# Causal self attention by chunks of four heads: four row groups for the scores, four output partition groups for the value products

## The chip, the cores and the metric

The kernel runs on one core of a Trainium2 chip. The metric is the device time of one launch in microseconds (us), taken as the median over runs. The core has a matrix engine (TensorE, PE in the profile, its weight loads as PEld), VectorE (DVE), ScalarE (ACT), GpSimd (POOL) and a queue for transfers (SyncE, SP). TensorE multiplies a stationary operand (the weights) by a moving one and writes to PSUM, eight banks of 512 f32 columns on 128 partitions; VectorE and ScalarE empty the banks.

## The reference

Four blocks act in turn on x, 8 batches of 224 tokens of 512 features, each added to x behind a layer norm and times tanh of a gate: a gated cross attention with a state-space filter, a causal self attention with a feed-forward, a second cross attention, and a quantized feed-forward. The change touches the attention of the second block:

```python
def attn(x, qkv_w, o_w):                       # H = 16 heads of hd = 32
    b, s, d = x.shape
    hd = d // H
    qkv = (x @ qkv_w.T).reshape(b, s, 3, H, hd).transpose(2, 0, 3, 1, 4)
    q, k, v = (qkv[0], qkv[1], qkv[2])
    a = jnp.einsum('bhqd,bhkd->bhqk', q, k) * hd ** (-0.5)
    mask = jnp.triu(jnp.ones((s, s), dtype=bool), 1)
    a = jax.nn.softmax(jnp.where(mask, -1000000000.0, a), axis=-1)
    out = jnp.einsum('bhqk,bhkd->bhqd', a, v).transpose(0, 2, 1, 3).reshape(b, s, d)
    return out @ o_w.T
...
x = x + attn(rmsnorm(x, n1_w), qkv_w, o_w)
x = x + moe(rmsnorm(x, n2_w), gate_w, up_w, down_w)
```

`moe` is here silu(x @ up) @ down (2048 hidden features), scaled for each token by a sum of gate weights. All of it is in f32.

## The kernel before

The program has five stages with a barrier behind each. Each engine has its own instruction stream, written by hand, and semaphores join them; what an engine does next is the order of the calls in its own `b_step`. The second block is the stage whose functions begin with `b_`.

It runs over `it` = 0 to 8: in iteration `it` each engine does the attention of batch `it` (the front) and the feed-forward of batch `it - 1` (the back), so the first has no back and the last no front. A batch has TB = 2 tiles of TP = 112 tokens, S = 224. `b_front1` transposes the normed tokens (L1553) and makes queries and keys (L1564) into `qkT`: chunk c of four holds heads 4c to 4c + 3, each on 32 partitions. `b_values` (L1573) makes the values with tokens on partitions.

The heads are then taken in four groups. Group q has the heads 4c + q, c = 0 to 3, so all its operands lie on partitions 32q to 32q + 31. On TensorE, `b_scores` (L1587) computes scores of the group, 112x112 for the first tile and 112x224 for the second, into three banks; `b_turn_p` (L1597) transposes twelve 112x112 blocks of exponentials into three banks; `b_av` (L1610, L1612) multiplies with the turned probabilities as weights and 32 columns of values moving, into bank 6 (first tile) and 7 (second), all 16 heads beside each other. Between them stand two of the eight `up` blocks of the feed-forward (L1625, 16 matmuls of 128x224 a group). Behind the groups come `b_down` of tile 0 (L1636), the last group's products, `b_down` of tile 1, the transposes of the divided attention output `Ob` (L1680), and the output projection (L1687).

VectorE adds the mask and takes the minimum of each head's row of negated scores (L2152, to `Sq`, `nmin`), copies the turned blocks to `PTq` (L2163), and in `b_norm` takes the reciprocals of the 32 sums (L2207) and multiplies (L2209). ScalarE takes exponentials with their sums `den` (L1156), evacuates `up` with Silu (L1113, the helper `from_bank`), and evacuates `Ob` turned to `oTs`. Exp and Silu need different tables, and each change loads one (ACT_TABLE_LOAD).

Banks 4 and 5 are handed out in the order of the list `BA`, banks 0 to 3 in that of `BD` (`ba_free`, `bd_free`): the n-th use of a set waits until the use that had the same bank before is emptied (`ba_emptied`, `bd_emptied`). In `BD` the three banks of a group's scores and the three of the turned probabilities of the group before alternate.

## Time and profile before

| | us |
|---|---|
| median of 3 runs | 3372.2 |
| range of the runs | 3366.64 to 3372.97 |
| span of the profiled execution, first to last instruction | 3369.8 |
| TensorE busy in it | 2895.5 |
| VectorE busy | 1542.0 |
| ScalarE busy | 1134.9 |
| GpSimd busy | 705.4 |

### The profile page before, as it was taken

How to read it: one execution, taken by the hardware profiler on the slowest of the kernel's cores; microseconds unless marked ns; L12 is line 12 of the kernel's file. 1: busy time of each engine (PE TensorE's matmuls, PEld its weight loads, DVE VectorE, ACT ScalarE, POOL GpSimd, SP SyncE). 2: the span in 40 equal slices, each digit the busy share in tenths (PEclk: the TensorE clock that was granted, in tenths of full speed). 3: DMA queues.
4: the chain of work that ended last, by engine and by line, in shares of the span. 5: the costliest groups of instructions: out<-in, count | busy, mean ns of one | idle time of the engine just before them, and what ended most of it. 6: DMA issues, size and time to landing. Idle time of an engine off the chain costs nothing.

```text
span 3369.8 us, 37590 instructions
## 1 busy us (share of the span) xinstructions
PE 2895.5 (86%) x11940; PEld 1805.0 (54%) x11940; DVE 1542.0 (46%) x3299; ACT 1134.9 (34%) x2132; POOL 705.4 (21%) x551
## 2 busy tenths in 40 slices
PE   5466777777679999889999999998999999999885
PEld 2443433333334444368667876775566666666542
DVE  7849999999711011122223222221333444333566
ACT  1014433433321221024323442331444444444452
POOL 2414656556541112210000000000022200000002
PEclk9557888888789999969999999999999999999898
DMA  4000000010130000110000000001111000000001
GB/s 148 0 30 29 29 29 29 29 35 8 63 116 6 6 9 11 58 50 1 1 0 0 0 0 0 0 0 59 52 50 44 6 15 15 15 15 0 0 0 44
DMA packets 39648, 84.43 MB, mean 25 GB/s; under 512 B 3848, under 2 KB 14728, under 8 KB 38520
## 3 DMA queue, kind: packets, MB, share of 16 engines
q1 hardware_dynamic: 39544, 83.21, 7.3%
q8 instruction: 45, 0.74, 0.1%
q14 instruction: 59, 0.48, 0.0%
HBM read 79.53 MB, written 3.67 MB: 25 GB/s over the span
## 4 chain that ended last, share of the span: by engine, by line
PE 67%; issue 15%; DVE 13%; ACT 2%; POOL 1%; DVEq 1%; DMA 1%; SPq 0%; POOLq 0%; ACTq 0%
PE psum L1523 7%; PE psum L1636 7%; PE psum L1625 6%; PE psum L1510 6%; PE psum L1786 5%; PE psum L1718 5%; PE psum L1774 4%; PE psum L1739 4%; PE psum L1706 3%; PE psum L1564 3%; DVE arena L1890 3%; PE psum L1587 2%; PE psum L1687 2%; PE psum L1573 2%; PE psum L1612 2%
## 5 line engine op out<-in xcount | busy, mean ns | idle before, releaser
L2290 DVE CUSTOM_DVE_ANT_0 arena<-psum,arena 112x750 f32<-112x750 f32 x128 | 120.3, 940 | 423.2 <-PE psum L1786 422.0
L1113 ACT ACTIVATE arena<-psum 128x448 f32<-128x448 f32 (+3 forms) x176 | 74.6, 447 | 474.8 <-PE psum L1680 277.1
L1523 PE MATMUL psum<-arena 128*112 128x512 f32 x512 | 224.0, 598 | 0.7 <-ACT arena L1088 0.7
L1636 PE MATMUL psum<-arena 128*112 128x512 f32 x512 | 223.2, 594 | 0.6 <-ACT arena L1113 0.6
L949 ACT ACTIVATE arena<-psum 112x512 f32<-112x512 f32 (+4 forms) x192 | 101.1, 560 | 310.0 <-PE psum L1448 97.6
L1625 PE MATMUL psum<-arena 128*128 128x224 f32 x1024 | 203.2, 357 | 0.0
L1625 PEld LDWEIGHTS psum<-arena 128*128 128x128 f32 x1024 | 192.8, 191 | 8.5 <-issue 8.2
L1510 PE MATMUL psum<-arena 128*128 128x448 f32 x512 | 193.2, 539 | 0.8 <-ACT arena L1080 0.8
L2105 DVE TENSOR_TENSOR arena<-psum,X 112x512 f32<-112x512 f32 x16 | 11.1, 692 | 378.4 <-PE psum L1523 378.4
L1786 PE MATMUL psum<-arena 64*112 64x375 f32 x512 | 181.7, 497 | 0.6 <-ACT arena L1222 0.6
L860 POOL TENSOR_TENSOR arena<-mvt 112x2 f32<-112x2 f32 x8 | 1.6, 195 | 833.4 <-DVE mvt L2223 833.4
L2029 DVE MATCH_REPLACE8 arena<-arena 112x750 f32<-112x750 f32 x192 | 176.0, 924 | 0.0
L2027 DVE MAX8 arena<-arena 112x8 f32<-112x750 f32 x192 | 170.4, 930 | 3.0 <-DVE arena L2057 1.5
L1718 PE MATMUL psum<-arena 125*64 125x112 f32 x1536 | 171.8, 263 | 0.0
L1272 ACT ACTIVATE arena<-arena 112x750 f32<-112x750 f32 x128 | 117.9, 921 | 148.7 <-DVE arena L2290 147.0
L1439 PE MATMUL psum<-arena 128*112 128x512 f32 x384 | 166.8, 594 | 0.4 <-ACT arena L949 0.4
L1523 PEld LDWEIGHTS psum<-arena 128*112 128x112 f32 x512 | 91.0, 178 | 131.7 <-issue 130.3
L1636 PEld LDWEIGHTS psum<-arena 128*112 128x112 f32 x512 | 89.5, 177 | 122.5 <-issue 121.5
L1718 PEld LDWEIGHTS psum<-arena 125*64 125x64 f32 x1536 | 146.0, 136 | 12.9
L1222 ACT ACTIVATE arena<-psum 128x375 f32<-128x375 f32 (+2 forms) x144 | 76.2, 534 | 224.5 <-PE psum L1739 94.5
L1510 PEld LDWEIGHTS psum<-arena 128*128 128x128 f32 x512 | 97.2, 190 | 96.3 <-issue 95.2
L1228 ACT ACTIVATE arena<-arena 112x750 f32<-112x750 f32 x128 | 117.7, 920 | 38.0 <-DVE arena L2261 38.0
(261 smaller groups left out, 5426.8 us busy)
## 6 DMA issues: line engine op xcount, KB each, us to landing
arena<-in_ctxT SPq DMA_DIRECT2D x16, 1125.0 KB, 5.5
arena<-in_ctx SPq DMA_DIRECT2D x8, 1125.0 KB
arena<-in_L_xattn_W SPq DMA_DIRECT2D x1, 4096.0 KB, 12.4
arena<-in_L_ffn_up_wT SPq DMA_DIRECT2D x1, 4096.0 KB, 12.4
arena<-in_L_ffn_down_wT SPq DMA_DIRECT2D x1, 4096.0 KB, 13.2
X<-in_x SPq DMA_DIRECT2D x4, 896.0 KB, 9.4
arena<-in_L_xattn_W SPq DMA_DIRECT2D x1, 3584.0 KB, 12.5
arena<-in_x SPq DMA_DIRECT2D x16, 224.0 KB, 2.5
```

Source lines behind the costliest of these rows:

```text
L1439: mm = pe.matmul(psum[0:TP, bank, :], cT[:, k, t * TP:(t + 1) * TP], wvf[:, k, j * D:(j + 1) * D], start=k == 0, stop=k == KV - 1)
L1510: mm = pe.matmul(psum[:, k % 4, 0:TQ * TP], w1[:, c, k * 128:(k + 1) * 128], hT[:, c, :], start=c == 0, stop=c == KD - 1)
L1523: mm = pe.matmul(psum[0:TP, 4 + t % 2, :], gT[:, k, t * TP:(t + 1) * TP], w2[:, k, :], start=k == 0, stop=k == KH - 1)
L1625: mm = pe.matmul(psum[:, bank, j * S:(j + 1) * S], wup[:, k, m * 128:(m + 1) * 128], hTb[:, k, :], start=k == 0, stop=k == KD - 1)
L1636: mm = pe.matmul(psum[0:TP, bank, :], gTb[:, k, t * TP:(t + 1) * TP], wd0[:, k, :], start=k == 0, stop=k == KH - 1)
L1718: mm = pe.matmul(psum[rows:rows + DH1, 7, at:at + TP], vc[:, c, heads], PTc[:, u % 2, c, :], start=c == 0, stop=c == GC - 1)
L1739: mm = pe.matmul(psum[:, bank, 0:GH], wk1[:, k, m * 128:(m + 1) * 128], cxTc[:, k, g * GH:(g + 1) * GH], start=k == 0, stop=k == KV - 1)
L1774: mm = pe.matmul(psum[0:GP, bank, :], cxTc[:, k, i * GP:(i + 1) * GP], wv1[:, k, :], start=k == 0, stop=k == KV - 1)
L1786: mm = pe.matmul(psum[0:TP, 2 * (u % 2) + g, 0:GH], qTc[rows, h // 2, t * TP:(t + 1) * TP], kTc[rows, h // 2, g * GH:(g + 1) * GH], start= ...
L2027: ins = V.max(m, S2[:, i, :])
L2029: ins = V.match_replace(S2[:, i, :], m, S2[:, i, :], TAKEN)
L2290: V.tensor_tensor_reduce(Pc[:, u % 4, :].rearrange("p (g m) -> p g m", g=2), psum[0:TP, 2 * (u % 2):2 * (u % 2) + 2, 0:GH], maskc.rearrang ...
```

## The change

The heads are now taken by chunk: chunk c has heads 4c to 4c + 3, on the four groups of 32 partitions.

- Scores: the four heads of a chunk go to four banks, one for each head (both tiles of tokens in one bank), and successive matmuls use successive row groups. All four banks are taken before the first matmul, and VectorE frees them in one step behind all eight minima.
- Value products: the values are the weights (32 columns), the turned probabilities move (224 and 112 columns), and the four heads write partitions 0, 32, 64, 96 onward of bank 6 or 7, in turn by chunk. The result is features by tokens, already turned.
- Division: `b_sum` takes, on VectorE, reciprocals of a chunk's 8 sums, each repeated 32 times (112x256, `rdenb`); `b_weights` transposes them on TensorE (two transposes, a bank of `BA`), ScalarE copies them to `Rbb`, and `b_normal` multiplies the product by them on VectorE into `oTs`.
- `b_norm`, `Ob` and its transposes and their evacuation are gone; `oTs` no longer shares memory with `gTb`, so ScalarE's first `up` evacuation doesn't wait for the output projection.
- Exponentials keep their number and shape; they are taken head by head.

The core of the diff (the orders of calls on TensorE and VectorE at its end):

```diff
-        oTs = gTb[:, 0:KD, :]
...
-        Ob = rb(TP, TB, D)
+        oTs = rb(128, KD, S)
+        Rbb = rb(128, S)
+        rdenb = rb(TP, 2, 8, DHS)
         nmin = rb(TP, 32)
-        den = rb(TP, TB, HS)
-        rden = rb(TP, TB, HS)
+        den = rb(TP, 32)
...
+        def b_ups():
+            o = []
+            for c in range(4):
+                o += named(("up", 8))[2 * c:2 * c + 2] + [("r", c - 2)] * (c >= 2)
+            return o
+        B_TAIL = [("r", 2), ("r", 3)]
...
+        def chunks(down):
+            o = [("s", (0, i)) for i in range(4)]
+            for c in range(1, 4):
+                o += [("s", (c, i)) for i in range(4)] + [("p", (c - 1, i)) for i in range(3)]
...
+            def b_weights(it, c):
+
+                past(act, b_["oT_done"], it * 4 + c)
+                from_bank(it, ("r", c), Rbb, lambda v: v[:, 0:S])
...
-            def b_scores(it, q):
-                if q == 0:
+            def b_scores(it, c):
+                if c == 0:
                     pe.wait_ge(b_["ba_emptied"], BA.at(it, ("qk", 3)))
-                rows = slice(32 * q, 32 * q + 32)
+                banks = [bd_free(it, ("s", (c, q))) for q in range(4)]
+                for t in range(TB):
+                    w = TP * (t + 1)
+                    for q in range(4):
+                        rows = slice(32 * q, 32 * q + 32)
+                        mm = pe.matmul(psum[0:TP, banks[q], t * TP:t * TP + w], qkT[rows, c, 0, t * TP:(t + 1) * TP],
+                                       qkT[rows, c, 1, 0:w], start=True, stop=True)
+                        if t:
+                            mm.then_inc(b_["bd_full"], 1)
+
+            def b_turn_p(it, c):
+                pe.wait_ge(b_["exp_b"], it * 32 + (8 * c + 8))
                 for g in range(3):
-                    bank = bd_free(it, ("s", (q, g)))
-                    for c in (range(4) if g == 0 else range(2 * g - 2, 2 * g)):
-                        t = int(g > 0)
-                        w = TP * (t + 1)
-                        at = c * TP if g == 0 else (c % 2) * w
-                        mm = pe.matmul(psum[0:TP, bank, at:at + w], qkT[rows, c, 0, t * TP:(t + 1) * TP],
-                                       qkT[rows, c, 1, 0:w], start=True, stop=True)
-                    mm.then_inc(b_["bd_full"], 1)
-
-            def b_turn_p(it, q):
-                pe.wait_ge(b_["exp_b"], it * 32 + (8 * q + 8))
-                for g in range(3):
-                    bank = bd_free(it, ("p", (q, g)))
-                    for i in range(4):
-                        at = (4 * g + i) * TP
-                        mm = pe.transpose(psum[0:TP, bank, i * TP:(i + 1) * TP], Sq[:, q % 2, at:at + TP],
+                    bank = bd_free(it, ("p", (c, g)))
+                    for q in range(4):
+                        at = (3 * q + g) * TP
+                        mm = pe.transpose(psum[0:TP, bank, q * TP:(q + 1) * TP], Sq[:, c % 2, at:at + TP],
                                           ident[0:TP, 0:TP])
                     mm.then_inc(b_["bd_full"], 1)
 
-            def b_av(it, q):
-                pe.wait_ge(b_["bd_emptied"], BD.at(it, ("p", (q, 2))))
-                if q == 0:
+            def b_av(it, c):
+                pe.wait_ge(b_["bd_emptied"], BD.at(it, ("p", (c, 2))))
+                if c == 0:
                     pe.wait_ge(b_["ba_emptied"], BA.at(it, ("v", 1)))
-                    if not first(it):
-                        pe.wait_ge(b_["av_emptied"], it * 3)
-                for c in range(4):
-                    h = 4 * c + q
-                    heads = slice(h * DHS, (h + 1) * DHS)
-                    pe.matmul(psum[0:TP, 6, heads], PTq[:, q % 2, c, :], vb[:, 0, heads], start=True, stop=True)
-                    for k in range(2):
-                        mm = pe.matmul(psum[0:TP, 7, heads], PTq[:, q % 2, 4 + 2 * c + k, :], vb[:, k, heads],
-                                       start=k == 0, stop=k == 1)
+                past(pe, b_["oT_done"], it * 4 + (c - 1))
+                for k in range(TB):
+                    for q in range(4):
+                        h = 4 * c + q
+                        mm = pe.matmul(psum[32 * q:32 * q + 32, 6 + c % 2, k * TP:S],
+                                       vb[:, k, h * DHS:(h + 1) * DHS],
+                                       PTq[:, c % 2, 3 * q + 2 * k:3 * q + 2, :] if k == 0 else
+                                       PTq[:, c % 2, 3 * q + 2, :], start=k == 0, stop=k == TB - 1)
                 mm.then_inc(b_["pt_done"], 1)
...
+            def b_weights(it, c):
+
+                pe.wait_ge(b_["rden_ready"], it * 4 + (c + 1))
+                bank = ba_free(it, ("r", c))
+                for t in range(TB):
+                    mm = pe.transpose(psum[:, bank, t * TP:(t + 1) * TP],
+                                      rdenb[:, c % 2, 4 * t:4 * t + 4, :].rearrange("p a d -> p (a d)"),
+                                      ident[0:TP, 0:TP])
+                mm.then_inc(b_["ba_full"], 1)
...
+                        if c >= 2:
+                            b_av(it, c - 2)
+                            b_weights(it, c - 2)
+                        if c >= 1:
+                            b_turn_p(it, c - 1)
                 if has_front(it):
                     b_turn_p(it, 3)
                     b_av(it, 2)
+                    b_weights(it, 2)
                 if has_back(it):
                     b_down(it, 0)
                 if has_front(it):
                     b_av(it, 3)
+                    b_weights(it, 3)
                 if has_back(it):
                     b_down(it, 1)
                 if has_front(it):
-                    for t in range(TB):
-                        bank = ba_free(it, ("oT", t))
-                        pe.wait_ge(b_["av_emptied"], it * 3 + (2 + t))
-                        for k in range(KD):
-                            mm = pe.transpose(psum[:, bank, k * TP:(k + 1) * TP], Ob[:, t, k * 128:(k + 1) * 128],
-                                              ident[0:TP, 0:TP])
-                        mm.then_inc(b_["ba_full"], 1)
+                    pe.wait_ge(b_["oT_done"], it * 4 + 4)
...
+                for q in range(4):
+                    name = ("s", (c, q))
+                    dve.wait_ge(b_["bd_full"], BD.at(it, name))
+                    dve.sem_inc(on["dve"], 1)
+                    for t in range(TB):
+                        n, w = 8 * c + 4 * t + q, TP * (t + 1)
+                        at, to = t * TP, (3 * q + t) * TP
+                        V.tensor_tensor_reduce(Sq[:, c % 2, to:to + w], psum[0:TP, BD.bank(it, name), at:at + w],
+                                               cm[t], 1.0, FAR, ALU.add, ALU.min, nmin[:, n:n + 1]
+                                               ).then_inc(b_["s_min"], 1)
+                dve.wait_ge(b_["s_min"], it * 32 + (8 * c + 8))
+                dve.sem_inc(b_["bd_emptied"], 4)
...
+            def b_sum(it, c):
+
+                dve.wait_ge(b_["exp_b"], it * 32 + (8 * c + 8))
+                V.reciprocal(rdenb[:, c % 2], den[:, 8 * c:8 * c + 8].unsqueeze(2).to_broadcast([TP, 8, DHS])
+                             ).then_inc(b_["rden_ready"], 1)
+
+            def b_normal(it, c):
+
+                dve.wait_ge(b_["pt_done"], it * 4 + (c + 1))
+                dve.wait_ge(b_["ba_emptied"], BA.at(it, ("r", c)))
+                V.tensor_tensor(oTs[:, c, :], psum[:, 6 + c % 2, 0:S], Rbb, ALU.mult).then_inc(b_["oT_done"], 1)
...
+                        if c == 3:
+                            b_normal(it, 0)
+                        if c >= 1:
+                            b_turned(it, c - 1)
+                            b_sum(it, c - 1)
                 if has_front(it):
+                    b_normal(it, 1)
                     b_turned(it, 3)
+                    b_sum(it, 3)
+                    b_normal(it, 2)
                 if has_back(it):
                     b_down(it, 0)
                 if has_front(it):
-                    b_norm(it)
+                    b_normal(it, 3)
```

TensorE, where the second group's `up` blocks end and the third group's scores begin, in the first full iteration; before (L1597 turns exponentials, L1587 is scores; `b_bd_emptied` is a freed bank, `b_exp_b` the exponentials):

```order
L1597 MATMUL psum<-ident,arena 112x112 [waits b_bd_emptied,b_exp_b]
L1597 MATMUL psum<-ident,arena 112x112 x3
L1597 MATMUL psum<-ident,arena 112x112 [waits b_bd_emptied]
L1597 MATMUL psum<-ident,arena 112x112 x3
L1597 MATMUL psum<-ident,arena 112x112 [waits b_bd_emptied]
L1597 MATMUL psum<-ident,arena 112x112 x3
L1587 MATMUL psum<-arena 112x112 [waits b_bd_emptied]
L1587 MATMUL psum<-arena 112x112 x3
L1587 MATMUL psum<-arena 112x224 [waits b_bd_emptied]
L1587 MATMUL psum<-arena 112x224
L1587 MATMUL psum<-arena 112x224 [waits b_bd_emptied]
L1587 MATMUL psum<-arena 112x224
```

And now (L1600 turns, L1589 is scores):

```order
L1600 MATMUL psum<-ident,arena 112x112 [waits b_bd_emptied,b_exp_b]
L1600 MATMUL psum<-ident,arena 112x112 x3
L1600 MATMUL psum<-ident,arena 112x112 [waits b_bd_emptied]
L1600 MATMUL psum<-ident,arena 112x112 x3
L1600 MATMUL psum<-ident,arena 112x112 [waits b_bd_emptied]
L1600 MATMUL psum<-ident,arena 112x112 x3
L1589 MATMUL psum<-arena 112x112 [waits b_bd_emptied]
L1589 MATMUL psum<-arena 112x112 x3
L1589 MATMUL psum<-arena 112x224 x4
L1637 MATMUL psum<-arena 128x224 [waits b_ba_emptied]
L1637 MATMUL psum<-arena 128x224 x7
```

The scores waited for their banks one by one, in three places; now one wait stands ahead of all of them.

VectorE, behind the fourth group's minima, in the same iteration; before (L2163 copies turned blocks, L2191 to L2197 finish a tile of `down`, L2207 and L2209 are `b_norm`):

```order
L2163 COPY arena<-psum 112x448 [waits b_s_min,b_pt_done,b_bd_full]
L2163 COPY arena<-psum 112x448 [waits b_bd_full] x2
L2163 COPY arena<-psum 112x448 [waits b_pt_done,b_bd_full]
L2163 COPY arena<-psum 112x448 [waits b_bd_full] x2
L2191 SCALAR_TENSOR_TENSOR arena<-psum,arena 112x512 [waits b_bd_full]
L2194 SCALAR_TENSOR_TENSOR X<-arena,gates,X 112x512 [waits b_down_done]
L2195 BN_STATS bn<-X 112x6 [waits b_down_done]
L2196 BN_AGGR mvt<-bn 112x2 [waits b_down_done]
L2197 COPY mv<-mvt 112x2 [waits b_down_done]
L2207 RECIPROCAL arena<-arena 112x32 [waits b_down_done,b_ba_full,b_pt_done,b_exp_b]
L2209 TENSOR_TENSOR arena<-psum,arena 112x512 [waits b_av_emptied] x2
```

And now (L2181 is `b_normal`, L2167 the copies, L2174 `b_sum`, L2208 begins `down`):

```order
L2181 TENSOR_TENSOR arena<-psum,arena 128x224 [waits b_s_min,b_ba_emptied,b_pt_done]
L2167 COPY arena<-psum 112x4x112 [waits b_pt_done,b_bd_full]
L2167 COPY arena<-psum 112x4x112 [waits b_bd_full] x2
L2174 RECIPROCAL arena<-arena 112x256 [waits b_exp_b]
L2181 TENSOR_TENSOR arena<-psum,arena 128x224 [waits b_ba_emptied,b_pt_done]
L2167 COPY arena<-psum 112x4x112 [waits b_pt_done,b_bd_full]
L2167 COPY arena<-psum 112x4x112 [waits b_bd_full] x2
L2174 RECIPROCAL arena<-arena 112x256 [waits b_exp_b]
L2181 TENSOR_TENSOR arena<-psum,arena 128x224 [waits b_ba_emptied,b_pt_done]
L2208 SCALAR_TENSOR_TENSOR arena<-psum,arena 112x512 [waits b_bd_full]
```

The one small reciprocal behind `down` became one of 256 columns for each chunk ahead of it, with the multiplies between the copies.

## Rows read from the trace of the kernel before

**Rows 1.** The page: span, then busy time, share and instructions of each engine.

```profile
span 3369.8 us, 37590 instructions
...
PE 2895.5 (86%) x11940; PEld 1805.0 (54%) x11940; DVE 1542.0 (46%) x3299; ACT 1134.9 (34%) x2132; POOL 705.4 (21%) x551
```

**Rows 2.** Windows: start and end, length, busy per engine, TensorE clock, DMA share, GB/s.

```profile
1443.00:1526.00 83.00, 76.34 (x330) 61.97 (x331) 21.73 (x85) 27.46 (x91) 0.78 (x4) 0.67 0.06 24
...
1744.00:1853.00 109.00, 107.32 (x536) 79.65 (x536) 27.56 (x104) 41.10 (x112) 1.32 (x4) 1.00 0.00 0
```

**Rows 3.** Timeline of TensorE, one full iteration: start us, busy us, line, tiles, rows.

```profile
1893.02 1.32 PE L1597 MATMUL psum<-ident,arena 112*112 112x112 f32 x12
1894.26 2.55 PE L1587 MATMUL psum<-arena 32*112 32x112 f32 x16
1896.74 6.32 PE L1625 MATMUL psum<-arena 128*128 128x224 f32 x32
1902.90 0.29 PE L1610 MATMUL psum<-arena 112*112 112x32 f32 x2
...
1905.19 1.34 PE L1597 MATMUL psum<-ident,arena 112*112 112x112 f32 x12
...
1917.39 2.50 PE L1597 MATMUL psum<-ident,arena 112*112 112x112 f32 x24
...
1922.21 13.97 PE L1636 MATMUL psum<-arena 128*112 128x512 f32 x32
1936.01 0.29 PE L1610 MATMUL psum<-arena 112*112 112x32 f32 x2
...
1952.11 0.93 PE L1680 MATMUL psum<-ident,arena 112*128 112x112 f32 x8
1953.29 7.12 PE L1687 MATMUL psum<-arena 128*112 128x512 f32 x16 [0.25 <-ACT arena L1113]
```

**Rows 4.** The same timeline in stage three: scores (L1786), value products (L1718).

```profile
2589.60 1.53 PE L1786 MATMUL psum<-arena 64*112 64x375 f32 x8
...
2606.70 1.51 PE L1786 MATMUL psum<-arena 64*112 64x375 f32 x4
...
2656.43 1.38 PE L1718 MATMUL psum<-arena 125*64 125x112 f32 x12
...
2658.57 2.22 PE L1718 MATMUL psum<-arena 125*64 125x112 f32 x24
```

**Rows 5.** VectorE by form in the full iteration: count, busy us, mean ns.

```profile
L2163 DVE COPY arena<-psum 112x448 f32<-112x448 f32 x12 | 6.7, 617 | 19.5 <-PE psum L1597 19.5
...
L2152 DVE CUSTOM_DVE_ANT_0 arena<-psum,arena 112x224 f32<-112x224 f32 x16 | 5.6, 389 | 2.9 <-DVE arena L2152 2.9
...
L2152 DVE CUSTOM_DVE_ANT_0 arena<-psum,arena 112x112 f32<-112x112 f32 x16 | 3.8, 275 | 3.9 <-PE psum L1587 3.4 <-DVE arena L2173 0.4
```

**Rows 6.** Timeline of VectorE in the full iteration: the copies after the first transposes.

```profile
1893.70 1.69 DVE L2163 COPY arena<-psum 112x448 f32<-112x448 f32 x3 [5.00 <-PE psum L1597]
```

**Rows 7.** Reciprocals of the whole span, by form: count, busy us, mean ns.

```profile
L1931 DVE RECIPROCAL arena<-arena 128x256 f32<-128x256 f32 x1 | 1.8, 1753 | 0.0
...
L2207 DVE RECIPROCAL arena<-arena 112x32 f32<-112x32 f32 x8 | 2.8, 353 | 11.8 <-PE psum L1612 8.4 <-DVE mv L2197 3.4
```

**Rows 8.** Timeline of ScalarE, exponentials of the fourth group, then `up` 6.

```profile
1908.01 0.39 ACT L1156 ACTIVATE arena<-arena 112x112 f32<-112x112 f32 x1 [3.06 <-DVE arena L2152]
...
1911.58 1.28 ACT L1113 ACT_TABLE_LOAD   x1
1912.87 0.54 ACT L1113 ACTIVATE arena<-psum 128x448 f32<-128x448 f32 x1
```

**Rows 9.** Timeline of TensorE, opening iteration: first scores, first output projection.

```profile
1469.65 4.94 PE L1587 MATMUL psum<-arena 32*112 32x112 f32 x32
...
1515.27 8.36 PE L1687 MATMUL psum<-arena 128*112 128x512 f32 x16
```

**Rows 10.** Windows, ten microseconds of the opening iteration.

```profile
1500.00:1510.00 10.00, 10.00 (x57) 10.00 (x55) 3.26 (x6) 0.00 (x0) 0.00 (x0) 0.50 0.00 0
```

115 lines of the change are left out of this document (36 added, 79 removed).

## The prediction

> **What bounds the kernel now.** I began with the page: the span is 3369.8 us and TensorE is busy in 86% of it [rows 1]. The diff touches one stage, the causal attention with its feed-forward, so I next cut the span into stretches of its iterations. It has one opening iteration (batch 0 alone, some 80 us), seven full ones of 109 us each (attention of batch `it`, feed-forward of batch `it - 1`), and a closing one without attention. In a full iteration TensorE is busy 107 of 109 us, at the full granted clock of 1.00, while VectorE has 28 us of work and ScalarE 41 [rows 2]. So a full iteration lasts as long as TensorE's queue, and a saving there is worth its length until another engine comes late. The timeline of TensorE in the iteration that starts at 1853 us gives the terms [rows 3]; what the reader should read there is the distance from one start to the next, since matmuls overlap and their busy times count the overlap twice.
>
> The opening iteration is different. TensorE is busy there too, but at a granted clock of 0.50, the lower of its two levels (1.2 GHz) [rows 10], when only scores, transposes and value products were in its queue.
>
> **Scores.** The work is the same 64 rows in the trace (each f32 matmul is two), 16 per chunk, half of them 112 and half 224 columns wide. Before, the 16 of a group all sit on one group of 32 rows of the array, and take 1896.74 - 1894.26 = 2.48 us [rows 3]. After, four successive matmuls sit on four row groups and four PSUM banks. Does the array run them at once? Stage three has the nearest case: its scores use two row groups in turn. There four rows alone take 1.51 us, and where two heads are issued back to back, eight rows take 1.53 us [rows 4]. So two row groups cost what one does. For four, the ends are 2.48/4 = 0.62 us (all at once, no entry cost) and 2.48 us (none at once); two at a time is 1.3 us with entry and exit. I take 0.75 us, near the first end, since the pair in rows 4 shows no loss at all; 0.13 us is for entry and exit. Saving: 4 x (2.48 - 0.75) = 6.9 us an iteration.
>
> The Trainium skill, "TensorE: Matmul & The Clock Gate", section on packing small matmuls, gives 3.07 times for four row tiles and 2.38 times for three column tiles. By the first figure a chunk of scores would be 0.81 us and the term 6.7 us. The trace agrees for two tiles; four are in no row.
>
> **Value products.** Before, each chunk has 24 rows with the probabilities as the weights and 32 columns streamed: 1905.19 - 1902.90 = 2.29 us [rows 3]. After, there are 16 rows: weights of 32 columns, streams of 224 (8 rows) and 112 (8 rows). Serial they would cost about what they do now: a row of 224 takes (1902.90 - 1896.74)/32 = 0.19 us, one of 112, as in the transposes, (1894.26 - 1893.02)/12 = 0.10 us, so 8 x 0.19 + 8 x 0.10 = 2.3 us. The gain is in the four groups of output partitions. The nearest rows are stage three's value products on two halves: 12 rows take 1.38 us, but 24 rows of two heads 2.22 us instead of 2.76, with the two halves overlapping in the middle only because one head's rows are queued behind all of the other's [rows 4]. In the change neighbours differ in group. Ends: 2.3/4 = 0.6 us plus entry, and 2.3 us plus entry, 2.6 us. I take 0.86 us: 0.6 and 0.26 for going into 32-column weights and back. Saving: 4 x (2.29 - 0.86) = 5.7 us.
>
> **The last step before the output projection.** Eight transposes of `Ob`, their evacuation and the wait end: 1953.29 - 1952.11 = 1.18 us [rows 3]. Eight transposes of `rdenb` come instead, two per chunk: 8 x 0.10 = 0.8 us. Saving 0.4 us. The wait on `oT_done` for the fourth chunk costs nothing: its multiply runs on VectorE under the second `down`, as long as the first (1936.01 - 1922.21 = 13.8 us); were this cover gone, the reciprocal and multiply would add some 2.5 us.
>
> **What the change adds as waits.** (1) `b_scores` now takes all four banks before its first matmul. For chunks 2 and 3 the fourth bank is the one that held the third set of transposed probabilities of the chunk before. Today those transposes start at 1893.02 and are issued by 1894.26; VectorE's copies start at 1893.70 and take 1.69 us, to 1895.39 [rows 3, 6]. TensorE used to start on scores meanwhile. Now it waits 1.13 us plus a wake-up, 1.25 us, twice: 2.5 us an iteration. Behind this wait stand the scores, the `up` matmuls and everything else on TensorE. (2) `b_sum` is a reciprocal of 112x256 on VectorE. Reciprocals are slow there: 112x32 took 353 ns, and the 128x256 one of the first stage 1753 ns [rows 7]. Four are 7 us of VectorE, in place of 0.35. Most are under TensorE's `up` blocks. The third is not: after the 24 transposes (2.4 us at 0.10 each) and the value products (0.86) TensorE reaches `b_weights` of chunk 2 at 3.3 us after the first transpose, but VectorE has its copies done at 2.4 and the reciprocal at 4.15. That wait is 1.0 us. Nothing below zero is possible for either: both are waits for work that must be done first.
>
> (3) `b_weights` of chunks 0 and 1 needs the bank of `up` 4 and 6, which ScalarE frees only after the chunk's exponentials. I set the chunk's scores at 0. The copies before them ended at -0.1, the reciprocal at 1.7, the first minimum at 2.0, and eight exponentials take 1911.58 - 1908.01 = 3.57 us, a table load 1.28, the activation 0.54 [rows 8]: 7.4 us. TensorE arrives at 0.75 + 6.2 + 0.86 = 7.8 us. Hidden, by 0.4 us only.
>
> VectorE's own load per chunk is 8 minima (4 x 0.275 + 4 x 0.389 = 2.7 us), three copies (1.7), a reciprocal (1.75) and a multiply of 128x224 (0.4, by the minimum of 112x224): 6.5 us [rows 5, 7]. ScalarE's is 3.6 + 2.6 for two table loads + 1.1 + 0.4 = 7.7 us. TensorE's chunk of about 10.5 us stays the longest.
>
> **Sum of a full iteration.** 6.9 + 5.7 + 0.4 - 2.5 - 1.0 = 9.5 us, seven times: 67 us.
>
> **The opening iteration.** From its first score matmul to the output projection it takes 1515.27 - 1469.65 = 45.6 us [rows 9], at the half clock for most of it. Afterwards TensorE has little to do between waits, so the path alternates: two chunks of minima (2.7 each, the first begun at about 0.3) empty their banks at 5.9 us; three sets of transposes (2.4 us at the half clock) with the last copy at 9.0; reciprocal and eight minima 4.2, to 13.2; transposes and copy to 16.4; reciprocal and minima to 20.6; two sets of transposes to 25.5; value products and the last copies to 28; the fourth products, weights, evacuation and multiply to about 31. That is 14 us less; bounds 8 (value products one after another) and 19 (full clock).
>
> **Total.** 67 + 14 = 81 us. From the span of 3369.8 us: 3289 us. The median of the three runs is 3372.2 us, 2.4 above this span, so I predict 3291 us.
>
> **The rivals.**
> A. Two tiles at a time, not four, for rows and columns. Rows 4 show only two. Scores 1.3 us (saving 4.7), products 1.4 us (3.6), the reciprocal's wait shrinks to 0.4: 4.7 + 3.6 + 0.4 - 2.5 - 0.4 = 5.8 us, times seven plus 10: 51 us, 3321 us.
> B. Row groups overlap, column groups do not, since a short stream at 32 columns is nowhere in the trace. Products 2.6 us: a loss of 1.2; 6.9 - 1.2 + 0.4 - 2.5 = 3.6 us, times seven plus 8: 33 us, 3339 us.
> C. Evacuation takes over: the 0.4 us of wait (3) is gone and `b_weights` of chunks 0 and 1 waits a microsecond each. 2 x 7 = 14 us less gain, 3305 us. The Trainium skill, "TensorEngine Tiling (Array Packing)", section on performance, warns of this: tiling speeds the matmuls and not the emptying of PSUM, so that copies can become the bound. In [rows 6] the 1.69 us of copies against 1.24 us of transposes agree with it, and that part is wait (1).
> D. The opposite: the waits overlap with less, for instance a reciprocal under 1 us because its input repeats each value 32 times. 1 us less wait an iteration and a shorter opening: 3279 us.
> E. Slower: the four tiles of a chunk run one after another. Then scores stay at 2.48, products rise by 1.2 us an iteration, the bank wait of 2.5 stays: 0.4 - 1.2 - 2.5 = -3.3 us, times seven, and about 3 more in the opening iteration: 3398 us. The change turns slower once less than 3.3 us of that gain comes. Rows 4 speak against it plainly. A second way to the same side is a clock that falls in full iterations as it does in the opening one [rows 10]; today the longest stretch without `up` or `down` (2.3 us of products, then 1922.21 - 1917.39 = 4.8 us) is 7 us long at 1.00 [rows 2, 3], and it becomes shorter.
>
> **How the numbers follow.** Forecast 0.58 (own range 3283 to 3300 us), A 0.13, B 0.08, C 0.07, D 0.08, E 0.06. The range takes in A, C and D and leaves out B and E, 0.14: 3270 to 3326 us. A measurement of this kernel tells a difference of about 0.2%, 7 us, from none. All cases but E are faster by more: 0.93; same 0.01; slower 0.06.
>
> **What would show it.** Starts of the first rows of a score chunk some 15 ns apart on four row groups and 0.75 us to the next `up`; 0.9 us per chunk of products; an idle of about 1.2 us before scores of chunks 2 and 3, released by VectorE's copy, and of 1 us before the third `b_weights`, released by a reciprocal of 1.7 us; full iterations of 99.7 us; the clock still 1.00 in them; the third stage unchanged. The prediction is wrong if the products show no overlap, if the reciprocal is much shorter or longer, or if TensorE waits for ScalarE's `up` evacuations.

## The result and the profile after

| | before | after |
|---|---|---|
| median of 4 runs each, us | 3369.8 | 3286.5 |
| range of the runs | 3366.6 to 3373.0 | 3285.7 to 3288.9 |
| ratio, 95% interval | | 0.975 (0.974 to 0.976) |
| span of the profiled execution | 3369.8 | 3284.3 |
| a full iteration | 109.2 | 99.06 |
| opening iteration, first scores to output projection | 45.6 | 31.45 |

The changed kernel is 83 us faster by the medians and 85.5 by the spans of the profiled executions; 81 were forecast. The forecast was 3291 us with a range of 3270 to 3326, so the time came out 4.5 us below it. Full iterations are measured from one start of the queries and keys (L1564 before, L1568 now) to the next.

The page, as in [rows 1]:

```profile
span 3284.3 us, 36964 instructions
...
PE 2781.2 (85%) x11684; PEld 1679.3 (51%) x11684; DVE 1579.4 (48%) x3339; ACT 1135.6 (35%) x2148; POOL 705.4 (21%) x551
```

TensorE's busy time fell by 114 us, the span by 85.5. The difference is new idle time of TensorE: 4.7 us in a full iteration where 1.9 stood, seven times, and most of the rest in the opening iteration. Windows, columns as in [rows 2]: two of the opening iteration, one full iteration.

```profile
1480.00:1490.00 10.00, 8.58 (x80) 5.39 (x80) 8.34 (x32) 4.76 (x22) 0.00 (x0) 0.50 0.01 2
1490.00:1500.00 10.00, 7.83 (x62) 5.79 (x60) 8.39 (x17) 3.22 (x15) 0.00 (x0) 0.66 0.01 2
...
1711.00:1810.00 99.00, 94.27 (x506) 65.14 (x505) 32.44 (x109) 41.36 (x114) 1.26 (x5) 1.00 0.00 0
```

In a full iteration TensorE is now busy 94 of 99 us, and still at 1.00. VectorE has 32 us instead of 28. The opening iteration still runs at 0.50 (1.2 GHz) for a good part, as in [rows 10].

The timeline of TensorE in one full iteration answers to [rows 3]. L1600 turns exponentials, L1589 is scores, L1637 `up`, L1612 value products, L1623 the transposes of `b_weights`, L1648 `down`; the bracket is the idle time ahead of a row and what ended it.

```profile
1808.34 12.37 PE L1568 MATMUL psum<-arena 128*128 128x224 f32 x64 [1.25 <-ACT arena L1119]
...
1844.73 1.31 PE L1600 MATMUL psum<-ident,arena 112*112 112x112 f32 x12
1847.15 0.84 PE L1589 MATMUL psum<-arena 32*112 32x112 f32 x16 [1.11 <-DVE arena L2167]
1847.92 6.32 PE L1637 MATMUL psum<-arena 128*128 128x224 f32 x32
1854.17 0.78 PE L1612 MATMUL psum<-arena 112*32 112x224 f32 x16
1854.88 0.41 PE L1623 MATMUL psum<-ident,arena 112*128 112x112 f32 x2
...
1867.92 0.78 PE L1612 MATMUL psum<-arena 112*32 112x224 f32 x16
1869.59 0.41 PE L1623 MATMUL psum<-ident,arena 112*128 112x112 f32 x2 [0.89 <-DVE arena L2174]
1869.83 13.90 PE L1648 MATMUL psum<-arena 128*112 128x512 f32 x32
...
1907.40 12.37 PE L1568 MATMUL psum<-arena 128*128 128x224 f32 x64 [1.25 <-ACT arena L1119]
```

The two L1568 rows are 99.06 us apart. Scores of a chunk: 1847.92 - 1847.15 = 0.77 us, where 2.48 stood. Products: 1854.88 - 1854.17 = 0.71 us, where 2.29 stood. `b_weights`: 0.24 us. Two idles are new: 1.11 us ahead of the scores, ended by VectorE's copies (once more, 1.10, in the next chunk), and 0.89 ahead of the third `b_weights`, ended by L2174, the reciprocal. VectorE's timeline shows both:

```profile
1845.41 1.69 DVE L2167 COPY arena<-psum 112x448 f32<-112x448 f32 x3 [4.49 <-PE psum L1600]
1847.01 1.74 DVE L2174 RECIPROCAL arena<-arena 112x256 f32<-112x256 f32 x1
...
1866.11 1.69 DVE L2167 COPY arena<-psum 112x448 f32<-112x448 f32 x3 [4.39 <-PE psum L1600]
1867.71 1.74 DVE L2174 RECIPROCAL arena<-arena 112x256 f32<-112x256 f32 x1
```

The copies start 0.7 us behind the first transpose and run until 1847.1, when TensorE goes on. Behind the third set the same copies, and then a reciprocal that runs to 1869.45; TensorE starts at 1869.59. ScalarE's timeline, from the end of the same chunk's exponentials:

```profile
1852.40 1.28 ACT L1119 ACT_TABLE_LOAD   x1
1853.69 1.13 ACT L1119 ACTIVATE arena<-psum 128x448 f32<-128x448 f32 x2
```

Its two activations empty `up` 4 and 5. With the 0.54 us of [rows 8] the first ends at 1854.23, and TensorE needs that bank at 1854.88: the wait that the forecast set at a margin of 0.4 us has one of 0.65. TensorE, opening iteration, as in [rows 9] (first scores, third scores, last transposes, output projection):

```profile
1469.22 0.84 PE L1589 MATMUL psum<-arena 32*112 32x112 f32 x16
...
1479.80 1.48 PE L1589 MATMUL psum<-arena 32*112 32x112 f32 x16 [0.81 <-DVE arena L2167]
...
1490.93 4.70 PE L1600 MATMUL psum<-ident,arena 112*112 112x112 f32 x24 [0.61 <-DVEq L2159]
...
1500.67 8.62 PE L1695 MATMUL psum<-arena 128*112 128x512 f32 x16 [1.00 <-DVE arena L2181]
```

1500.67 - 1469.22 = 31.45 us.

### The profile page after: what moved, and what is told of

Same layout as the page of the kernel before. It is cut to its first block, busy times and chain, and to the rows that moved or that the text cites. A ratio compares the mean times of both kernels' runs of the same rounds, so it can differ in the third digit from the quotient of the medians.

```text
span 3284.3 us, 36964 instructions
## 1 busy us (share of the span) xinstructions
PE 2781.2 (85%) x11684; PEld 1679.3 (51%) x11684; DVE 1579.4 (48%) x3339; ACT 1135.6 (35%) x2148; POOL 705.4 (21%) x551
## 4 chain that ended last, share of the span: by engine, by line
PE 65%; issue 16%; DVE 14%; ACT 2%; POOL 1%; DVEq 1%; DMA 1%; SPq 0%; POOLq 0%; ACTq 0%
PE psum L1527 7%; PE psum L1648 7%; PE psum L1637 6%; PE psum L1514 6%; PE psum L1794 5%; PE psum L1726 5%; PE psum L1782 4%; PE psum L1747 4%; PE psum L1714 3%; PE psum L1568 3%; DVE arena L1898 3%; PE psum L1577 2%; PE psum L1695 2%; PE psum L1353 2%; PE psum L1774 2%
## 5 line engine op out<-in xcount | busy, mean ns | idle before, releaser
L1648 PE MATMUL psum<-arena 128*112 128x512 f32 x512 | 222.3, 592 | 0.6 <-ACT arena L1119 0.6
L1637 PE MATMUL psum<-arena 128*128 128x224 f32 x1024 | 203.1, 357 | 0.0
L1637 PEld LDWEIGHTS psum<-arena 128*128 128x128 f32 x1024 | 192.7, 191 | 8.5 <-issue 6.1
L1119 ACT ACTIVATE arena<-psum 128x224 f32<-128x224 f32 (+3 forms) x192 | 76.5, 423 | 297.7 <-PE psum L1623 142.5
L1648 PEld LDWEIGHTS psum<-arena 128*112 128x112 f32 x512 | 89.4, 177 | 122.6 <-issue 121.6
```

The lines of the kernel that those rows point to most:

```text
L1637: mm = pe.matmul(psum[:, bank, j * S:(j + 1) * S], wup[:, k, m * 128:(m + 1) * 128], hTb[:, k, :], start=k == 0, stop=k == KD - 1)
L1648: mm = pe.matmul(psum[0:TP, bank, :], gTb[:, k, t * TP:(t + 1) * TP], wd0[:, k, :], start=k == 0, stop=k == KH - 1)
```

## The experiments

The theory: rows and columns of the array that lie in different groups of 32 work at once, four deep; against that stand two new kinds of wait, for the fourth bank and for the reciprocal. The rivals: the gain comes from somewhere else (fewer instructions, their order, fewer waits for banks), or the waits cost something else than they seem to.

**Each side alone.** e1 keeps the scores by chunk and takes products, `b_norm` and the transposes of `Ob` from the kernel before. The part of its edit in the products:

```diff
-                for k in range(TB):
-                    for q in range(4):
-                        mm = pe.matmul(psum[32 * q:32 * q + 32, 6 + c % 2, k * TP:S],
...
+                for q in range(4):
+                    pe.matmul(psum[0:TP, 6, heads], PTq[:, c % 2, 3 * q, :], vb[:, 0, heads], start=True, stop=True)
+                    for k in range(2):
+                        mm = pe.matmul(psum[0:TP, 7, heads], PTq[:, c % 2, 3 * q + 1 + k, :], vb[:, k, heads],
```

> Scores by chunk on four row groups, as in the change; value products, division and the turning of the divided output as in the kernel before. Theory (the row groups give 6.8 us a full iteration, the bank wait ahead of chunks 2 and 3 takes 2.3 back, the product side gives the rest): full iterations of 109.2 - 6.8 + 2.3 = 104.7 us, the opening some 8 us shorter, about 3330 us. Rival (the gain is nearly all on the product side, since the bank wait eats the scores' gain): over 108 us an iteration, about 3360 us.

Measured: 3335.3 us beside 3370.3 of the kernel before, ratio 0.990 (0.988 to 0.992). Full iterations 104.75 us: 4.45 less than before, which is 4 x 1.71 for the scores less two bank waits of 1.18. The product side gives the other 5.7 us of an iteration, and 11 of the 14 us of the opening one, which here took 42.4 us: only 3.2 less than before, where I expected some 8.

**Is it the row groups?** e2 puts all four heads of a chunk on row group 0, e3 uses groups 0 and 1 in turn. Count and shapes stay, and the scores are of the wrong heads.

```diff
-                        rows = slice(32 * q, 32 * q + 32)
+                        rows = slice(0, 32)
```

```diff
-                        rows = slice(32 * q, 32 * q + 32)
+                        rows = slice(32 * (q % 2), 32 * (q % 2) + 32)
```

> The change, but the four heads' scores all use the operands on partitions 0 to 31, so one row group of the array (three of four heads get another head's scores; the time is that of the same work in series). Theory (the four row groups run at once): scores of a chunk go from 0.77 to 2.5 us, full iterations from 99.1 to 105.9 us, total about 3340 us. Rival (the gain came from fewer bank waits and the order, not from the array): under 100 us an iteration, about 3290 us.

> The change, but the scores of the four heads use only row groups 0 and 1 in turn (heads 2 and 3 get the operands of heads 0 and 1). Theory (the cost is that of the fullest row group, 8 rows now, plus 0.2 us): 1.3 us a chunk, full iterations of 101.3 us, about 3304 us. Rival (a second limit, such as the issue of rows, already binds at four groups): no longer than 0.9 us a chunk, about 3290 us.

TensorE's timeline in e2 (line numbers as in the changed kernel, in e3 to e5 too):

```profile
1879.45 2.55 PE L1589 MATMUL psum<-arena 32*112 32x112 f32 x16
1881.93 8.01 PE L1637 MATMUL psum<-arena 128*128 128x224 f32 x32
...
1892.35 6.32 PE L1637 MATMUL psum<-arena 128*128 128x224 f32 x32
...
1900.93 3.27 PE L1589 MATMUL psum<-arena 32*112 32x112 f32 x16 [1.11 <-DVE arena L2167]
1904.13 8.92 PE L1637 MATMUL psum<-arena 128*128 128x224 f32 x32
```

And in e3:

```profile
1946.18 1.41 PE L1589 MATMUL psum<-arena 32*112 32x112 f32 x16
1947.51 8.01 PE L1637 MATMUL psum<-arena 128*128 128x224 f32 x32
...
1956.78 6.32 PE L1637 MATMUL psum<-arena 128*128 128x224 f32 x32
```

Scores take 1881.93 - 1879.45 = 2.48 us on one group, 1947.51 - 1946.18 = 1.33 on two, 0.77 on four. The term is the array's: 3.2 times with four. The totals missed, though. e2 took 3390.0 us, ratio 1.006 (1.004 to 1.008), **slower than the kernel before**, and its full iterations 112.5 us instead of 105.9. The rows show where: an `up` pair is 8.01 us behind the first scores and 6.32 behind the second. Scores and pair are 3.27 + 8.92 in a third place, where 2.55 + 6.32 are usual, behind a bank wait of 1.11; the first place has no idle ahead of it. The granted clock of two windows of 110 us is 0.94, where the kernel before has 1.00. e3 took 3314.7 us, 0.984 (0.982 to 0.985), and its iterations 101.2 to 104.7 us: the shortest is what the array alone gives, the others lie one or two times 1.7 us above it, and the whole is 11 us over the 3304 that I expected.

**Is it the column groups?** e4 writes all four heads of a chunk to partitions 0 to 31, one after another. Only one head's product survives. e8 keeps the four groups and issues both matmuls of a head before the next head.

```diff
-                for k in range(TB):
-                    for q in range(4):
+                for q in range(4):
+                    for k in range(TB):
                         h = 4 * c + q
-                        mm = pe.matmul(psum[32 * q:32 * q + 32, 6 + c % 2, k * TP:S],
+                        mm = pe.matmul(psum[0:32, 6 + c % 2, k * TP:S],
```

```diff
-                for k in range(TB):
-                    for q in range(4):
+                for q in range(4):
+                    for k in range(TB):
```

> The change, but the value products of the four heads are all written to output partitions 0 to 31, head after head (each overwrites the one before; the output is that of other work, the time that of one column group). Theory (four column groups run at once): products of a chunk go from 0.7 to 2.5 us; the wait ahead of the third weights, 0.9 us, is covered by it, so full iterations of 99.1 + 7.2 - 0.9 = 105.4 us, and some 8 us more in the opening: about 3338 us. Rival (products are short already through the wide moving side, not through the column groups): 99 us an iteration, about 3287 us.

> The change, but the value products are issued head by head (both matmuls of a head, then the next head) and not round the four output groups. Theory (the array takes up rows of another group from behind in its queue, as it did with the two heads issued one behind the other in the third stage): 0.71 us a chunk as before, same time, 3286 us. Rival (only neighbours overlap): about 1.4 us a chunk, the wait ahead of the third weights shorter by it, full iterations of 101.2 us, about 3301 us.

TensorE's timeline in e4:

```profile
1869.69 2.47 PE L1612 MATMUL psum<-arena 112*32 112x224 f32 x16
1872.09 0.41 PE L1623 MATMUL psum<-ident,arena 112*128 112x112 f32 x2
...
1889.21 0.41 PE L1623 MATMUL psum<-ident,arena 112*128 112x112 f32 x2
```

1872.09 - 1869.69 = 2.40 us on one group, 0.71 on four: 3.4 times. The third `b_weights` (1889.21) has no idle ahead of it, as the products now cover the reciprocal. Iterations are 104.9 us, the whole 3325.9, 0.987 (0.985 to 0.989), where I expected 3338. The 8 us more that I expected of the opening iteration did not come: it took 31.4 us, with a clock of 0.86 and 1.00 in the two windows where the changed kernel has 0.50 and 0.66. Its transposes show what that gives back: the second twelve take 1.31 us there and 2.46 in the changed kernel. Why the clock rose sooner no run separates. e8 took 3288.9 us, 0.974 (0.972 to 0.976), its 16 rows 0.80 us instead of 0.78: neighbours in the queue may share a group, and rows of the next group still overlap with theirs.

**The two waits.** e5 issues the transposes between the two `up` blocks of a chunk, so that the second block covers the copies. e6 takes the reciprocal of 8 sums and repeats it with a copy. e7 does both.

```diff
                         b_up(it, 2 * c)
+                    if has_front(it) and c >= 1:
+                        b_turn_p(it, c - 1)
+                    if has_back(it):
                         b_up(it, 2 * c + 1)
...
-                        if c >= 1:
-                            b_turn_p(it, c - 1)
```

```diff
-                V.reciprocal(rdenb[:, c % 2], den[:, 8 * c:8 * c + 8].unsqueeze(2).to_broadcast([TP, 8, DHS])
-                             ).then_inc(b_["rden_ready"], 1)
+                V.reciprocal(rden8[:, c % 2, :], den[:, 8 * c:8 * c + 8]).then_inc(b_["rden8_ready"], 1)
+                dve.wait_ge(b_["rden8_ready"], it * 4 + (c + 1))
+                V.tensor_copy(rdenb[:, c % 2], rden8[:, c % 2, :].unsqueeze(2).to_broadcast([TP, 8, DHS])
+                              ).then_inc(b_["rden_ready"], 1)
```

> The change with one call moved on TensorE: the transposes of chunk c - 1 stand between the two up blocks of chunk c instead of behind them. Theory (TensorE's two waits of 1.17 us ahead of the scores of chunks 2 and 3 are for the copies of the transposes just issued): both go, and nothing else comes late; the wait ahead of the third weights stays: full iterations of 96.8 us, 16 us less in all, about 3270 us. Rival (the copies now collide with the minima on VectorE or the exponentials come late, and the wait returns at the transposes or at the weights): 98 us or more, over 3280 us.

> The change, but VectorE takes the reciprocal of a chunk's 8 sums (112x8, some 0.2 us) and repeats it in a copy to 112x256 (some 0.35 us and a wait on itself) instead of one reciprocal of 112x256 (1.74 us). Theory (the third weights wait 0.9 us for that reciprocal, and the opening iteration has three of them in its chain): full iterations of 98.2 us, opening 4 us shorter, about 3276 us. Rival (the wait ahead of the third weights is for the copies or the multiply): 99 us an iteration, 3284 us or more.

> Both edits together. Theory: they act on different waits, so the gains add up: full iterations of 95.9 us, about 3260 us. Rival (the second wait is only uncovered by taking the first away, or the reverse): no better than the better of the two alone, about 3270 us.

TensorE in e5:

```profile
1837.70 3.29 PE L1637 MATMUL psum<-arena 128*128 128x224 f32 x16
1840.83 1.32 PE L1600 MATMUL psum<-ident,arena 112*112 112x112 f32 x12
1841.99 3.21 PE L1637 MATMUL psum<-arena 128*128 128x224 f32 x16
1845.12 0.78 PE L1612 MATMUL psum<-arena 112*32 112x224 f32 x16
1845.83 0.41 PE L1623 MATMUL psum<-ident,arena 112*128 112x112 f32 x2
1846.17 0.84 PE L1589 MATMUL psum<-arena 32*112 32x112 f32 x16
...
1856.56 0.78 PE L1612 MATMUL psum<-arena 112*32 112x224 f32 x16
1857.27 0.41 PE L1623 MATMUL psum<-ident,arena 112*128 112x112 f32 x2
```

No idle ahead of the scores (1846.17) or of the third `b_weights` (1857.27): the last transposes are now 12, not 24, so the copies and the reciprocal before them are long done. Iterations are 95.80 us, 3.26 less than in the changed kernel: 2 x 1.18 and 0.96 make 3.32. I had expected the third wait to stay, and 96.8 us. The whole took 3266.0 us beside 3376.4 before, 0.967 (0.966 to 0.969). VectorE in e6, by form, columns as in [rows 7]:

```profile
L2177 DVE COPY arena<-arena 112x256 f32<-112x256 f32 x4 | 1.2, 293 | 0.1
L2175 DVE RECIPROCAL arena<-arena 112x8 f32<-112x8 f32 x4 | 0.8, 191 | 0.0
```

0.19 + 0.29 = 0.48 us in place of 1.74. Its iterations are 98.09 us, the third wait's 0.97 less, and the whole 3279.5 us, 0.971 (0.970 to 0.973). The opening iteration took 30.1 us, 1.4 less than in the changed kernel and not the 4 that I expected. e7 took 3262.0 us, 0.966 (0.964 to 0.968): 95.79 us an iteration, no better than e5, whose third wait was gone already. That the two savings add up is refuted in the full iterations: the 95.9 us expected of e7 came, but e5 alone has it. e7 has the lowest median, yet the intervals of the two ratios overlap, and of the 4 us between their medians only about 1 lies in the opening iteration (31.75 us and 32.68) and nearly nothing in the full ones; the rest lies outside them, where the two kernels are the same.

**The clock.** e2 and e3 left a loss that neither the array's own time nor idle time explains: a granted clock that falls for a few microseconds. Two theories: TensorE's waits bring the clock down (then e5's order should cure it), or the serial scores do. e9 and e10 are e2 and e3 with e5's order. e11 gives that order to the kernel before, which has no such waits. e12 is e1 with all scores on one row group.

```diff
@@ e9, against e5
-                        rows = slice(32 * q, 32 * q + 32)
+                        rows = slice(0, 32)
@@ e10, against e5
-                        rows = slice(32 * q, 32 * q + 32)
+                        rows = slice(32 * (q % 2), 32 * (q % 2) + 32)
@@ e12, against e1
-                        rows = slice(32 * q, 32 * q + 32)
+                        rows = slice(0, 32)
@@ e11, against the kernel before
                         b_up(it, 2 * q)
+                    if has_front(it) and q >= 1:
+                        b_turn_p(it, q - 1)
+                    if has_back(it):
                         b_up(it, 2 * q + 1)
```

> Both edits of two earlier runs: all four heads' scores on the operands of partitions 0 to 31 (one row group; three of four heads get another head's scores), and the transposes between the two up blocks. With the second edit alone a full iteration is 95.8 us. Theory (the array's serial rows cost 6.8 us an iteration, and the rest of the 13.4 us that the first edit cost was a clock that fell where serial scores met TensorE's idle wait): without the wait the clock stays at 1.00, 102.6 us an iteration, about 3316 us. Rival (the clock falls behind serial scores whether TensorE waited or not): 107 us or more, 3345 us and over.

> As the run before it, but the scores use row groups 0 and 1 in turn (heads 2 and 3 get the operands of heads 0 and 1). Theory: 1.33 us a chunk of scores, no fall of the clock, 95.8 + 2.3 = 98.1 us an iteration, about 3283 us. Rival (the clock falls all the same, as in some iterations of the run with two row groups and the old order): iterations between 98 and 102 us that differ among themselves, 3290 us or more.

> The kernel before, with the transposes of group q - 1 between the two up blocks of group q (as in the fifth run, which did it to the changed kernel). It has serial scores on one row group and long value products. Theory (serial scores alone don't bring the clock down; before, no iteration of 109.2 us lost anything to it, and TensorE waited for no bank): 109.2 us an iteration, clock 1.00, same time, about 3372 us. Rival (that the kernel before lost nothing was a matter of where its serial scores happened to lie): iterations 1.7 us longer or a multiple of it, clock under 1.00, 3384 us or more.

> The first run (scores by chunk, product side of the kernel before), with all four heads' scores on the operands of partitions 0 to 31, one row group (three of four heads get another head's scores). Theory (the short value products of the change play no part; serial scores next to TensorE's bank waits bring the clock down): 104.75 + 6.8 = 111.6 us an iteration for the array alone, and 1.7 us or more on top. Rival (the clock falls only where the products are short too): 111.6 us an iteration, clock 1.00, about 3385 us.

| | scores on groups | bank waits | array alone, us | measured, us | clock | ratio to before |
|---|---|---|---|---|---|---|
| before | 1 | no | 109.2 | 109.2 | 1.00 | 1 |
| e11 | 1 | no | 109.2 | 115.7 | 0.94 | 1.011 (1.009 to 1.012) |
| e12 | 1 | yes | 111.6 | 119.8 | 0.92 | 1.021 (1.019 to 1.022) |
| e2 | 1 | yes | 105.9 | 112.5 | 0.94 | 1.006 (1.004 to 1.008) |
| e9 | 1 | no | 102.6 | 105.9 | 0.97 | 0.990 (0.988 to 0.991) |
| e3 | 2 | yes | 101.3 | 101.2 to 104.7 | 0.98 | 0.984 (0.982 to 0.985) |
| e10 | 2 | no | 98.0 | 98.05 and 99.7 | 0.98 | 0.975 (0.973 to 0.976) |
| after | 4 | yes | 99.06 | 99.06 | 1.00 | 0.975 (0.974 to 0.976) |
| e5 | 4 | no | 95.8 | 95.80 | 1.00 | 0.967 (0.966 to 0.969) |

"Measured" is the usual full iteration; "array alone" is that of the nearest kernel without falls, changed by the scores' own duration and the waits. The clock is of a window of 110 us of full iterations. One such window of e11, and behind it the same of the kernel before; the third line is e11 in one stretch of 3 us:

```profile
1640.00:1750.00 110.00, 108.13 (x509) 78.62 (x507) 27.57 (x104) 40.71 (x110) 0.00 (x0) 0.94 0.00 1
```

```profile
1640.00:1750.00 110.00, 108.12 (x542) 80.44 (x542) 27.63 (x104) 41.32 (x112) 1.32 (x4) 1.00 0.00 1
```

```profile
1891.00:1894.00 3.00, 3.00 (x9) 2.45 (x8) 1.91 (x11) 2.98 (x15) 0.00 (x0) 0.50 0.00 0
```

TensorE in e11 (L1564 queries and keys, L1587 scores, L1625 `up`, L1597 transposes):

```profile
1865.66 12.37 PE L1564 MATMUL psum<-arena 128*128 128x224 f32 x64 [1.24 <-ACT arena L1113]
...
1888.09 3.32 PE L1587 MATMUL psum<-arena 32*112 32x112 f32 x16
1891.34 8.87 PE L1625 MATMUL psum<-arena 128*128 128x224 f32 x32
1900.14 2.55 PE L1587 MATMUL psum<-arena 32*112 32x112 f32 x16
...
1922.22 3.33 PE L1587 MATMUL psum<-arena 32*112 32x112 f32 x16
1925.48 5.84 PE L1625 MATMUL psum<-arena 128*128 128x224 f32 x16
...
1981.33 8.96 PE L1564 MATMUL psum<-arena 128*128 128x224 f32 x46 [1.24 <-ACT arena L1113]
```

Scores of 3.32 us instead of 2.55 and then `up` rows of 8.87 instead of 6.32, again 3.33 and 5.84 where 2.55 and 3.29 are usual, no idle ahead of any: (0.77 + 2.55) x 2 = 6.6 us, which accounts for the 6.5 between 115.67 (1981.33 - 1865.66) and 109.2. The reorder that gives the changed kernel 3.3 us an iteration costs the old one 6.5. So TensorE's bank waits are not needed for the clock to fall, and e12 (8.2 us lost) shows that short products are not either. e9 loses 3.3 us where e2 loses 6.6; it differs from e2 in its waits and in its order, and which of the two halves the loss isn't separated. Both theories of e9's expectation missed in part. e10 has no bank waits and the full iterations still differ by 1.7 us, as its rival said; its 3287 us lie between the two forecasts.

What stays open is why a fall begins where it does. What TensorE did shortly before doesn't decide it: in e11 the rows from 40 us ahead of the start of an iteration (1865.66) to the scores at 1888.09 have the lengths and distances of those of the kernel before, which keeps 1.00 there. e10 shows it within one execution. Two of its full iterations:

```profile
1613.33 12.37 PE L1568 MATMUL psum<-arena 128*128 128x224 f32 x64 [1.25 <-ACT arena L1119]
...
1637.09 6.32 PE L1637 MATMUL psum<-arena 128*128 128x224 f32 x32
...
1711.38 12.37 PE L1568 MATMUL psum<-arena 128*128 128x224 f32 x64 [1.25 <-ACT arena L1119]
...
1735.14 8.01 PE L1637 MATMUL psum<-arena 128*128 128x224 f32 x32
```

The first `up` pair begins 23.76 us behind the start in both, and TensorE's rows agree to 0.01 us from 68 us ahead of that start on; yet one pair takes 6.32 us at a clock of 1.00 and the other 8.01 at 0.78. ScalarE's rows agree as well, from the start of the iteration to the pair. So the order of TensorE's rows alone doesn't fix a fall. Whether something older matters, or the moment at which a stretch comes, no run here separates. That four row groups keep the clock up rests on seven kernels whose profiled executions show no fall in the full iterations, and not on a mechanism.

## Why the prediction was right, and where it was off

- **What bounds the kernel.** A saving on TensorE is worth its length in full iterations: held. 6.84 (scores) + 6.32 (products) + 0.2 (last step) - 2.36 (bank waits) - 0.96 (third `b_weights`) = 10.0 us by the terms as measured, 10.1 by the iterations. Seven of these and 14.2 of the opening are 85 us, and the spans differ by 85.5; the third stage, as forecast, has the same median for its score rows (475 ns). The medians differ by 83.3: the runs of the kernel before spread over 6 us (3366.6 to 3373.0), and its fourth run brought the median from the forecast's 3372.2 to 3369.8.
- **Scores.** 0.77 us, forecast 0.75. e2 and e3 show that the row groups make it. Four rows of a chunk are under way within 25 ns of the first (1847.15 to 1847.17), so their starts lie some 7 ns apart, forecast 15. An estimate by the figure of the Trainium skill ("TensorE: Matmul & The Clock Gate", on packing small matmuls), 3.07 times for four row tiles with 512 columns, is 0.81 us; here, with 112 and 224 columns, four groups measured 3.2 times.
- **Products: the mis-sized term.** I took 0.86 us, with 0.26 for going into 32-column weights and back; it measured 0.71. The way in and out costs 0.71 - 2.40/4 = 0.11 us. Four times 0.15 us is 0.6 us an iteration and 4 of the 4.5 us by which the forecast is off; the smaller misses in the other terms nearly cancel. The rival that columns don't overlap is refuted by e4.
- **Last step.** Saving 0.2 us, forecast 0.4: two transposes of `b_weights` are 0.24 to 0.25 us, not 0.20. A small miss the other way.
- **Bank waits.** 1.18 us each (2.42 from transposes to scores, 1.24 before), forecast 1.25; e5 takes both away.
- **Reciprocal.** 1.74 us, forecast 1.75 from [rows 7]; the wait was 0.96, forecast 1.0, and e6 removes it. The rival of a reciprocal under 1 us because its input repeats fell, but a reciprocal without the repeats has that time.
- **Wait for ScalarE's `up` evacuation.** Hidden, by 0.65 us, forecast 0.4. The warning of the Trainium skill ("TensorEngine Tiling (Array Packing)", section "Performance Considerations"), that tiling doesn't speed up the emptying of PSUM, agrees with VectorE's copies (1.69 us against 1.24 of transposes), which made the bank waits; ScalarE's evacuation stayed hidden by 0.65 us.
- **Opening iteration.** 31.45 us, forecast 31. The total was right by luck: misses of both signs cancelled. The first transposes were due at 5.9 us and came at 7.3 (1476.53), and so the third scores at 10.6 (1479.80) and not at 9.0. The forecast let the minima of two chunks follow each other. But each chunk takes all four banks, so TensorE waits 2.72 us for the first chunk's minima before it issues the second's scores, and VectorE then stands idle for 1.74 us. Each later leg was shorter than forecast: 7.2 us to the fourth scores for 7.4 (where the sum has 4.2 us for a reciprocal and eight minima, its own terms give 4.4), 3.9 to the last transposes for 4.2, and 9.7 from there (1490.93) to the output projection for 10.4, with the clock at 0.66 in the window from 1490. The bound of 8 us of gain for serial products was too low: e4 still gained 14, with a clock that rose earlier.
- **The clock.** I gave its fall in full iterations a part of a chance of 0.06 and argued that shorter stretches of scores and products make it less likely. The clock stayed at 1.00; but e2 shows that with serial scores and the same product side it does not, and the kernel would have been slower than before. The mechanism of that rival is real. What sets the changed kernel apart from e2 is only that its scores run on four groups, and for that I had no argument from rows; that the clock stayed up was in this respect luck.

## What to carry to other kernels

Small matmuls of 32 rows or 32 output columns should go to different groups, close to each other in the queue: on f32 that gave 3.2 and 3.4 times, and since TensorE bounded the stage the savings came through, less 3.3 us an iteration of new waits. Having shortened such a piece, look at what it used to cover: here VectorE's copies and a reciprocal became visible, and moving one call of transposes between two long blocks covered both (3.3 us an iteration, all of what e7 adds in the full ones). Try such a reorder with a trace of the granted clock beside it, since the same one made the old kernel slower.

## What the runs showed of the hardware that I had not expected

- The clock falls to the lower level in stretches that have no idle of TensorE in or just ahead of them (e11). In full iterations it stayed at 1.00 in every kernel with scores on four row groups, with or without waits, and fell in each with scores on one or two groups except the kernel before. Against e2, four groups are therefore worth 13.4 us an iteration, 6.8 of them the array's and 6.6 the clock's.
- An iteration without waits and with the same instructions may be 6.5 us longer by their order alone (e11).
- In e3 and e10 the losses come in steps of 1.7 us, so that iterations of one and the same program are 98.05 and 99.7 us long (e10), though TensorE's rows agree for 90 us ahead of the point where they part.
- In the opening iteration slower, serial products cost nothing (e4: 31.4 us): the clock stood at 0.86 and 1.00 where it stood at 0.50 and 0.66 with the four groups.
- A reciprocal of 112x256 takes 1.74 us, one of 112x8 with a repeating copy 0.48.
